# Latent attention stage: the identity with the input, first weights in one pack, head maps built on GpSimd, masks behind the scores

## The chip, the cores and the metric

The kernel runs on the eight cores of one Trainium2 chip. Each core computes one of eight sequences by itself, with the same program and the same weights. The metric is the device time of one execution in microseconds, that of the slowest core.

## The reference, cut to what matters

A decoder of four layers, on 128 tokens of 128 features. Every layer has a self part, a cross part over a context and a feed-forward part, each behind a layer norm and added to the residual. The change lies in the very first part, a causal attention with 16 heads of 8 features that works in a latent space of 32:

```
h = layernorm(x)
q, k, v = split(h @ c_attn_w.T + c_attn_b)          # 16 heads of 8
q_l, k_l, v_l = q @ q2l.T + b, k @ kv2l.T + b, v @ kv2l.T + b   # 8 -> 32, the same map for every head
q_l, k_l = rope(q_l), rope(k_l)                     # x*cos + swapped(x)*sin
q_l = q_l @ wqk.T + b
y = softmax(causal(q_l @ k_l.T / sqrt(32))) @ v_l
x = x + (heads(y @ l2o.T + b)) @ cproj.T + b
```

The context's keys and values for the four cross parts are computed ahead, when an engine has time.

## The kernel before

Everything is written out by hand, engine by engine. A stage is a set of five functions (`vector`, `scalar`, `gpsimd`, `tensor` and the loads), each a straight list of instructions with waits on semaphores, and an engine runs the lists of all stages one behind the other. The order in the code is the order on the engine. What an engine has finished is counted in `pe_done`, `act_done`, `vec_done` and `pool_done`, and `loaded[pack]` tells that a pack of weights has landed. Weights are laid out on the host in packs, one DMA for each, issued by SP (input, then packs, then the big later ones) and by ScalarE (the first two).

The first stage is `latent_stage`. Heads are held in four groups (rounds) of four slots. TensorE first multiplies zeros (`fill`, 512 columns each) while the input is under way, then turns the normalised tile with the identity (L242). It builds `mixed`, the product of the latent value map and the output map (L728); makes queries (L733) and keys (L735); joins `mixed` to the value weights (L739) and to the biases (L741, L744); turns the context (L747); and brings queries and keys to the latent space with `rope`, four times four products on row groups of 32 (L718): `q_first` and `q_second` are the query's map with its swapped form, `k_lat` and `k_swap` the key's. VectorE adds the biases and multiplies by the tables of cosines and sines (L659), and adds the key's two parts (L663). After two small fills comes the product of the values (L757), then `wqk` on the turned queries (L762, the map step).

Scores are taken twice. L775 makes them with a query in each row, whose smallest value is found by VectorE (L491) and split in two bf16 halves by GpSimd (L472, L474); L406 makes them with a key in each row, and L417 subtracts the minimum from these (the shift) before ScalarE's exponentials (L460). Both are built on top of a mask product that writes the causal mask into the bank first: `by_key_masks` (L387) and `by_key_turned_masks` (L391), four products of 512 columns each. L424 and L432 then sum and weigh, L788 is the output product, and the next stage's layer norm begins on VectorE (L200).

Of the kernel before, what the change touches and what calls it, by code (L numbers as in the profile page):

```python
# [70 lines left out]
FILLS = dict(turned=1, ropes=2, recurrence=3, rstd=1, scaled=1, start=9, norm=7, lines=3, mask=3, q=2, score0=0, score1=0, score2=0, turn0=0, turn1=0,  # L71
# [24 lines left out]
def build(nc, packs, rows_dram, x_dram, ctx_dram, out_dram, order):  # L96
    with ExitStack() as stack:
# [30 lines left out]
        residual, context, normed, after_ln = (sb(x, [128, D]) for x in ("residual", "context", "normed", "after_ln"))  # L128
# [25 lines left out]
        ident, slot_mask = W("C", "identity"), W("C", "slot")  # L154
# [68 lines left out]
        def residual_copy(act, s, source):  # L223
            act.wait_ge(vec_done, V.after(f"{s}.xn"))
            act.copy(residual[:], source).then_inc(act_done, A.step(f"{s}.residual"))
# [18 lines left out]
        def start_sum(pe, s, n, bias_row=None, more=()):  # L244
# [3 lines left out]
            pe.matmul(out_bank(n), ident, residual[:], start=True, stop=False)  # L248
# [151 lines left out]
        def by_key_tensor(pe, s, query, key, table, masked=False, early_sum=None):  # L400
# [4 lines left out]
            def scores(g, j):  # L405
                pe.matmul(scores_of(g)[:, j], key(g, j), query(g, j), start=not masked and j == 0, stop=False,  # L406
                          skip_group_check=True)
# [32 lines left out]
            if early_sum is not None:  # L440
                pe.wait_ge(pool_done, G.after(f"{s}.residual"))
                pe.wait_ge(vec_done, V.after(f"{s}.lowest0"))
                pe.matmul(out_bank(early_sum), ident, residual[:], start=True, stop=False)
# [33 lines left out]
        def residual_bias(pool, s, pack, name, engine_done, ready):  # L477
# [3 lines left out]
            pool.tensor_tensor(residual[:], residual[:], W(pack, name), ALU.add).then_inc(  # L481
# [142 lines left out]
        def latent_stage():  # L624
            s, n = "L0a", new_stage()
            k_lat, k_swap, q_first, q_second, q_map = (scratch[:, j] for j in range(5))
            mixed, joined, value_bias, map_bias = scratch[:, 5, 0:LAT], scratch[:, 6, 0:128], small[:, 4:5], small[:, 5:6]
            qk = [scratch[:, 7, 0:128], scratch[:, 7, 128:256]]
            tiles = {"q_first": q_first, "q_second": q_second, "k_lat": k_lat, "k_swap": k_swap}
# [6 lines left out]
            k_bank, context_bank, mixed_bank = psum[:, 2, 0:128], psum[:, 4, 0:128], psum[:, 5, 0:LAT]  # L636
            first_q_bank, map_bank, bias_bank = psum[:, 3, 0:128], bank(0), psum[:, 5, 511:512]
            joined_banks, value_bank = psum[:, ROUNDS:2 * ROUNDS, 256:256 + LAT], psum[:, 4, 384:512]

            def vector(vec):  # L640
# [6 lines left out]
                ln_vector(vec, s, residual[:], lambda e: e.wait_ge(loaded["x"], 16))  # L647
# [20 lines left out]
            def scalar(act):  # L668
                act.dma_start(weights["Q"][:], packs["Q"]).then_inc(loaded["Q"], 16)
                act.dma_start(weights["U"][:], packs["U"]).then_inc(loaded["U"], 16)  # L670
                ln_scalar(act, s)
                act.wait_ge(loaded["C"], 16)
# [9 lines left out]
                act.wait_ge(pe_done, P.after("contextT"))  # L682
                act.copy(joined.rearrange("p (g c) -> p g c", g=ROUNDS), joined_banks).then_inc(
                    act_done, A.step(f"{s}.joined"))
                act.activation(value_bias, bias_bank, ACT.Identity, bias=W("Q", "l2o_b")).then_inc(
                    act_done, A.step(f"{s}.value_bias"))
                act.copy(contextT[:], context_bank).then_inc(act_done, A.step("contextT"))
# [8 lines left out]
                    act_done, A.step(f"{s}.q_map"))  # L696
                by_key_scalar(act, s)
# [3 lines left out]
            def gpsimd(pool):  # L701
# [5 lines left out]
                for p in packs_with_context:  # L707
                    last = pool.memset(values[p][:], 0.0)
# [3 lines left out]
                pool.wait_ge(loaded["C"], 16)  # L712
                ahead_pool(pool, act_done, A, "L0", s)

            def rope(pe, name):
                for g in range(ROUNDS):
                    part = slice(LAT * g, LAT * g + LAT)
                    last = pe.matmul(rope_banks(name)[:, g], W("R", name, part=part), qk[name[0] == "k"][part],  # L718
# [3 lines left out]
            def tensor(pe):  # L722
                pe.wait_ge(vec_done, V.after("zeros16"))
                fill(pe, bank(6), FILLS["start"])
                pe.wait_ge(loaded["C"], 16)
                ln_tensor(pe, s, 0)
                pe.wait_ge(loaded["U"], 16)
                pe.matmul(mixed_bank, W("U", "lat_k"), W("U", "l2o", 0, LAT), start=True, stop=True).then_inc(  # L728
                    pe_done, P.step(f"{s}.mixed"))
                fill(pe, bank(4), FILLS["turned"])  # L730
                pe.wait_ge(loaded["Q"], 16)
                pe.wait_ge(vec_done, V.after(f"{s}.xnT"))
                pe.matmul(first_q_bank, W("Q", "wq"), normedT, start=True, stop=True).then_inc(  # L733
                    pe_done, P.step(f"{s}.q"))
                pe.matmul(k_bank, W("Q", "wk"), normedT, start=True, stop=True).then_inc(pe_done, P.step(f"{s}.k"))  # L735
                pe.wait_ge(act_done, A.after(f"{s}.mixed"))
                for g in range(ROUNDS):
                    part = slice(LAT * g, LAT * g + LAT)
                    pe.matmul(joined_banks[:, g], W("U", "wv", part=part), mixed[part], start=True, stop=True,  # L739
                              skip_group_check=True)  # L740
                pe.matmul(bias_bank, W("U", "l2o"), W("Q", "k_lat_b"), start=True, stop=False, skip_group_check=True)  # L741
                for g in range(ROUNDS):
                    part = slice(LAT * g, LAT * g + LAT)
                    pe.matmul(bias_bank[part], mixed[part], W("U", "v_b", part=part), start=False, stop=True,  # L744
                              skip_group_check=True)
# [1243 lines left out]
```

## Time and profile before

| | |
|---|---|
| median of three runs | 210.21 us (210.18 to 211.03) |
| the profiled execution | 210.12 us |
| its span on the slowest core (core 2) | 208.3 us |
| spans of the eight cores | 205.6 to 208.3 us |
| TensorE busy on core 2 | 193.3 us (93%) |
| VectorE, ScalarE, GpSimd busy | 99.3, 83.3, 29.4 us |

The profile shows one execution, on the core that took longest. All stages stand one behind the other, so a busy share of the whole says little about the first 23 us, in which the stage of the change lies. TensorE's busy time holds the fills, which compute nothing. The span runs from the first to the last instruction of a core; the time of the execution has 1.82 us around it.

### The profile page before, as it was taken

What the parts mean: (1) busy time and instruction counts of PE and PEld (TensorE: products, weight loads), DVE (VectorE), ACT (ScalarE), POOL (GpSimd) and SP (SyncE); (2) the same over time, 40 slices, a digit from 0 to 9 for tenths busy, and PEclk for the clock granted to TensorE, in tenths of its full rate; (3) what the DMA queues carried; (4) which work ended last, traced back from release to release, by engine and by line L of the source; (5) the groups of instructions that cost most, each with busy time, mean ns of one, the idle gap of its engine ahead of it and who ended that gap; (6) DMA issues with size and microseconds to landing.
All of it is one profiled execution on the core that took longest, in us unless ns stands there. A gap on an engine that the chain in (4) does not pass through costs nothing.

```text
span 208.3 us, 5757 instructions; the slowest of 8 cores (205.6 to 208.3 us)
## 1 busy us (share of the span) xinstructions
PE 193.3 (93%) x2492; PEld 101.6 (49%) x2492; DVE 99.3 (48%) x282; ACT 83.3 (40%) x295; POOL 29.4 (14%) x72
## 2 busy tenths in 40 slices
PE   7999999999897899999999999999999998998973
PEld 2748666865483343333334333333574373854431
DVE  2167363647555733500704997000714955336654
ACT  3224525885145362333332333333555451519230
POOL 5002239069220001000001000000300000100000
PEclk9999999999999999999999999999999999999999
DMA  6992000499300000000000000000000000000000
GB/s 117 269 311 92 3 0 3 156 327 269 164 3 0 0 3 0 3 3 3 0 3 5 5 0 3 3 3 0 3 3 0 0 0 3 0 3 0 0 0 14
DMA packets 2191, 9.24 MB, mean 44 GB/s; under 512 B 243, under 2 KB 1267, under 8 KB 1779
## 3 DMA queue, kind: packets, MB, share of 16 engines
q1 hardware_dynamic: 1878, 8.55, 13.5%
q8 instruction: 19, 0.31, 0.7%
q10 hardware_dynamic: 288, 0.33, 0.6%
q14 instruction: 6, 0.05, 0.1%
HBM read 8.82 MB, written 0.07 MB: 43 GB/s over the span
## 4 chain that ended last, share of the span: by engine, by line
PE 80%; DVE 10%; ACT 3%; issue 3%; DMA 1%; POOL 1%; DVEq 0%; POOLq 0%
PE psum L236 16%; PE psum L1463 15%; PE psum L230 7%; PE psum L417 5%; PE psum L1700 3%; PE psum L424 2%; PE psum L397 2%; PE psum L406 2%; DMA residual<-in_x 1%; PE psum L265 1%; PE psum L1710 1%; PE psum L432 1%; PE psum L242 1%; DVE normed L206 1%; PE psum L1682 1%
## 5 line engine op out<-in xcount | busy, mean ns | idle before, releaser
L236 PE MATMUL psum<-zeros 128*32 128x320 bf16 x250 | 54.0, 297 | 0.0
L1442 ACT ACTIVATE scratch<-psum 128x1 f32<-128x1 f32 x128 | 21.9, 171 | 48.2 <-PE psum L1463 47.6
L1463 PEld LDWEIGHTS psum<-scratch,weights_L 128*32 128x32 f32 x1016 | 20.0, 108 | 43.2 <-ACT scratch L1442 42.5
L230 PE MATMUL psum<-zeros 128*128 128x512 bf16 x133 | 36.2, 399 | 1.0 <-DVE zeros L641 1.0
L1463 PE MATMUL psum<-scratch,weights_L 128*32 128x1 f32 x1016 | 30.8, 181 | 2.0
L230 PEld LDWEIGHTS psum<-zeros 128*128 128x128 bf16 x133 | 13.1, 104 | 15.0 <-issue 4.1
L460 ACT ACTIVATE probs<-psum 128x512 f32<-128x512 f32 x20 | 11.1, 598 | 19.0 <-PE psum L417 19.0
L186 ACT ACT_TABLE_LOAD x12 | 15.4, 1283 | 1.8 <-PEq L1985 1.6
L236 PEld LDWEIGHTS psum<-zeros 128*32 128x32 bf16 x250 | 15.5, 96 | 0.0
L491 DVE TENSOR_REDUCE lowest<-psum 128x4 f32<-128x512 f32 x20 | 12.5, 684 | 6.1 <-PE psum L397 4.1
L417 PE MATMUL psum<-minus,lowest 128*128 128x128 bf16 x160 | 11.1, 220 | 0.2 <-POOL lowest L474 0.2
L593 POOL TENSOR_TENSOR key_blocks_L<-keysT_L,weights_C 128x512 f32<-128x512 f32 x4 | 4.2, 1038 | 49.3 <-DVE keysT_L L580 29.6
L417 PEld LDWEIGHTS psum<-minus,lowest 128*128 128x128 bf16 x160 | 9.0, 98 | 2.1 <-POOL lowest L474 0.5
L217 ACT ACTIVATE log_var<-moments,ln_eps 128x1 f32<-128x1 f32 x11 | 3.2, 294 | 15.9 <-DVE moments L202 15.4
L472 POOL CAST lowest<-lowest 128x4 bf16<-128x4 f32 x15 | 2.8, 188 | 40.6 <-DVE lowest L491 39.4
L1700 PE MATMUL psum<-weights_M,normedT_padded 128*128 128x512 f32 x16 | 7.4, 604 | 0.0
L341 ACT ACTIVATE probs<-psum,lowest 128x128 f32<-128x128 f32 x16 | 5.6, 377 | 3.4 <-DVE lowest L355 3.4
L933 DVE COPY raw_qT<-psum 128x120 f32<-128x120 f32 x1 | 0.3, 282 | 13.3 <-PE psum L910 13.3
L424 PE MATMUL psum<-probs,sum_blocks 128*32 128x128 f32 x160 | 6.3, 276 | 0.0
L469 POOL TENSOR_SCALAR lowest<-lowest,rstd_wide 128x4 f32<-128x4 f32 x3 | 0.9, 298 | 35.4 <-DVE lowest L491 35.4
L206 DVE TENSOR_SCALAR normed<-psum,moments,rstd 128x128 f32<-128x128 f32 x9 | 3.7, 410 | 4.5 <-ACT rstd L219 4.5
L200 DVE BATCH_NORM_STATS2 stats<-psum 128x6 f32<-128x128 f32 x9 | 2.7, 300 | 6.1 <-PE psum L896 2.3
(412 smaller groups left out, 290.0 us busy)
## 6 DMA issues: line engine op xcount, KB each, us to landing
weights_L<-in_L SPq DMA_DIRECT2D x1, 2369.0 KB, 11.4
weights_M<-in_M SPq DMA_DIRECT2D x1, 2248.0 KB, 18.6
weights_X<-in_X SPq DMA_DIRECT2D x1, 1153.0 KB, 12.8
weights_L<-in_L SPq DMA_DIRECT2D x1, 613.0 KB, 9.7
weights_X<-in_X SPq DMA_DIRECT2D x1, 527.0 KB, 8.0
weights_L<-in_L SPq DMA_DIRECT2D x1, 448.0 KB, 13.1
weights_R<-in_R SPq DMA_DIRECT2D x1, 256.0 KB, 5.8
weights_V<-in_V SPq DMA_DIRECT2D x1, 224.0 KB, 6.4
```

Of the source, the lines that this page charges most:

```text
L186: act.preload_act_table_set(name)
L206: vec.tensor_scalar(normed[:], source, moments[:, 0:1], rstd[:], ALU.subtract, ALU.mult).then_inc(vec_done, V.step(f"{s}.xn"))
L230: pe.matmul(target, zeros16[:], over_slots(zeros16[:])[:, 0:target.shape[-1] // T], start=True, stop=True)
L236: pe.matmul(psum[32 * j:32 * j + 32, n, 0:5 * 64], zeros16[:, 0:32], zeros16[:, 0:64].unsqueeze(1).broadcast_to([128, 5, 64]), start=True, ...
L341: last = act.activation(probs[:, g, j], score_bank(g, j), ACT.Exp, bias=lowest[:, h:h + 1], scale=-1.0, accum_out=sums[:, h:h + 1])
L417: last = pe.matmul(scores_of(g)[:, j], lowest16[:, part, h:h + 1].broadcast_to([128, T]), minus16[:], start=False, stop=part == 1, skip_gr ...
L424: last = pe.matmul(psum[LAT * j:LAT * j + LAT, 2, 0:128], sum_blocks[:, LAT * g:LAT * g + LAT], probs[:, g, j], start=g == 0, stop=g == RO ...
L460: act.activation(probs[:, g].rearrange("p j k -> p (j k)"), bank(TURNED[g]), ACT.Exp, scale=-1.0).then_inc(act_done, A.step(f"{s}.exp{g}"))
L491: vec.tensor_reduce(lowest[:, SLOTS * g:SLOTS * g + SLOTS], slots(bank(g)), AXIS_X, ALU.min).then_inc(vec_done, V.step(f"{s}.lowest{g}"))
L1442: act.activation(states[:, t:t + 1], bank(2)[:, t:t + 1], ACT.Tanh).then_inc(state_made, 1)
L1463: last = pe.matmul(psum[32 * j:32 * j + 32, 2, t:t + 1], W("L2", "wh", 32 * j, 32), states[:, t - 1:t], start=False, stop=True, skip_group ...
L1700: pe.matmul(hidden_bank(e), normedT, W("M2", "experts", e * 2 * EH, 2 * EH), start=False, stop=True).then_inc(pe_done, P.step(f"{s}.hidden ...
```

## The change

In words, by engine:

- Loads. SP's first DMA brings the input and the identity in one tile `residual_and_identity` of 256 columns; the separate pack `C` is gone. ScalarE's first DMA is `Q` with what was `Q` and `U` (with a narrower `l2o`), 553 columns, and its second is `R`, now 134 columns: the query's and the key's map for one head and the two small masks of `C`. On SP follow `L0`, `V0` and only then the context. The four ready-made rope matrices (512 columns) are no longer loaded.
- GpSimd builds them: two products of a broadcast map and the slot mask, 256 columns each (L724, L729), between the clears of the value tables.
- TensorE: one fill fewer at the start; the bias product becomes four products of 32 columns ahead of the keys (L758); keys ahead of queries; the turn of the context goes behind the first three masks (L799); the query ropes come ahead of the values, which come ahead of the key ropes; three small fills in place of two. The four turned masks leave their place ahead of the scores: two stand behind the first scores (L392), and two between the shifts (L412).
- ScalarE: a copy of the first bias (L689); the value bias adds to it; the copy of the turned context goes behind the query map.

```diff
-    "C": [("identity", 128), ("slot", SLOTS), ("less", 2)],
-          ("k_swap_b", 1), ("wqk_b", 1), ("l2o_b", 1)],
-    "U": [("lat_k", 128), ("l2o", ROUNDS * LAT), ("wv", D), ("v_b", 1)],
-    "R": [("q_first", 128), ("q_second", 128), ("k_lat", 128), ("k_swap", 128)],
+          ("k_swap_b", 1), ("wqk_b", 1), ("l2o_b", 1),
+          ("lat_k", 128), ("l2o", LAT), ("wv", D), ("v_b", 1)],
+    "R": [("q_maps", 2 * LAT), ("k_maps", 2 * LAT), ("slot", SLOTS), ("less", 2)],
...
-FILLS = dict(turned=1, ropes=2, recurrence=3, rstd=1, scaled=1, start=9, norm=7,
+FILLS = dict(turned=1, ropes=3, recurrence=3, rstd=1, scaled=1, start=8, norm=7,
...
+        residual_and_identity = sb("residual_and_identity", [128, D + 128])
+        residual, ident = residual_and_identity[:, 0:D], residual_and_identity[:, D:D + 128]
...
             def shift(g):
+                if late_mask is not None and g not in masked:
+                    pe.matmul(bank(TURNED[g]), late_mask[:], over_slots(ident16[:]), start=False, stop=False,
+                              skip_group_check=True)
...
                 act.wait_ge(pe_done, P.after(f"{s}.mixed"))
                 act.copy(mixed, mixed_bank).then_inc(act_done, A.step(f"{s}.mixed"))
+                act.wait_ge(pe_done, P.after(f"{s}.bias_first"))
+                act.activation(bias_first, bias_bank, ACT.Identity, bias=W("Q", "l2o_b")).then_inc(
+                    act_done, A.step(f"{s}.bias_first"))
...
-                for p in packs_with_context:
+                for p in packs_with_context[:2]:
+                    pool.memset(values[p][:], 0.0)
+
+                pool.wait_ge(loaded["R"], 16)
+                pool.tensor_tensor(
+                    head_maps[:, 0:256].rearrange("p (j m l) -> p j m l", j=SLOTS, m=2),
+                    W("R", "q_maps").rearrange("p (m l) -> p m l", m=2).unsqueeze(1).broadcast_to([128, SLOTS, 2, LAT]),
+                    slot_mask.unsqueeze(2).unsqueeze(3).broadcast_to([128, SLOTS, 2, LAT]), ALU.mult).then_inc(
+                    pool_done, G.step(f"{s}.q_maps"))
...
+                pe.wait_ge(pool_done, G.after(f"{s}.q_maps"))
                 pe.wait_ge(act_done, A.after(f"{s}.q"))
                 rope(pe, "q_first")
                 rope(pe, "q_second")
-                pe.wait_ge(act_done, A.after("contextT"))
+                pe.wait_ge(act_done, A.after(f"{s}.value_bias"))
+                pe.matmul(value_bank, normedT, joined, start=True, stop=True, skip_group_check=True).then_inc(
+                    pe_done, P.step(f"{s}.v"))
+                fill(pe, bank(6)[:, 256:512], FILLS["ropes"])
+                pe.wait_ge(pool_done, G.after(f"{s}.k_maps"))
+                pe.wait_ge(act_done, A.after(f"{s}.v"))
                 rope(pe, "k_lat")
                 rope(pe, "k_swap")
...
                 pe.wait_ge(vec_done, V.after(f"{s}.k_swap"))
-                by_key_turned_masks(pe, causal16, range(ROUNDS))
+                pe.wait_ge(loaded["ctx"], 16)
+                pe.transpose(context_bank, context[:], ident).then_inc(pe_done, P.step("contextT"))
...
+                by_key_turned_masks(pe, causal16, (0, 1))
+                pe.wait_ge(act_done, A.after("contextT"))
...
-                sync.dma_start(residual[:], x_dram).then_inc(loaded["x"], 16)
-                sync.dma_start(weights["C"][:], packs["C"]).then_inc(loaded["C"], 16)
-                sync.dma_start(context[:], ctx_dram).then_inc(loaded["ctx"], 16)
-                sync.dma_start(weights["R"][:], packs["R"]).then_inc(loaded["R"], 16)
+                sync.dma_start(residual_and_identity[:], x_dram).then_inc(loaded["x"], 16)
                 sync.dma_start(weights["L0"][:], packs["L0"]).then_inc(loaded["L0"], 16)
                 sync.dma_start(weights["V0"][:], packs["V0"]).then_inc(loaded["V0"], 16)
+                sync.dma_start(context[:], ctx_dram).then_inc(loaded["ctx"], 16)
```

On TensorE, from the turn of the normalised tile to the map step (L762 before, L792 now), the program stood so; `scratch` holds `mixed`, the queries and keys and the turned tiles, and `weights_R` the rope matrices:

```order
L242 MATMUL psum<-weights_C,normed 128x128
L728 MATMUL psum<-weights_U 128x32
L230 MATMUL psum<-zeros16 128x512
L733 MATMUL psum<-normedT_padded,weights_Q 128x128
L735 MATMUL psum<-normedT_padded,weights_Q 128x128
L739 MATMUL psum<-scratch,weights_U 128x32 x4
L741 MATMUL psum<-weights_Q,weights_U 128x1
L744 MATMUL psum<-weights_U,scratch 32x1 x4
L747 MATMUL psum<-weights_C,context 128x128
L718 MATMUL psum<-scratch,weights_R 128x128 x16
L230 MATMUL psum<-zeros16 128x256 x2
L757 MATMUL psum<-scratch,normedT_padded 128x128
```

and stands now (the first L744 rows are the query ropes, the second the key ropes):

```order
L243 MATMUL psum<-residual_and_identity,normed 128x128
L754 MATMUL psum<-weights_Q 128x32
L758 MATMUL psum<-weights_Q 32x1 x4
L231 MATMUL psum<-zeros16 128x512
L763 MATMUL psum<-normedT_padded,weights_Q 128x128
L764 MATMUL psum<-normedT_padded,weights_Q 128x128
L769 MATMUL psum<-scratch,weights_Q 128x32 x4
L773 MATMUL psum<-weights_Q,scratch 32x1 x4
L744 MATMUL psum<-scratch 128x128 x8
L782 MATMUL psum<-scratch,normedT_padded 128x128
L231 MATMUL psum<-zeros16 128x256 x3
L744 MATMUL psum<-scratch 128x128 x8
```

The full bias product and the context's turn have left this stretch, four narrow products have come in ahead of the keys, and the value product with the small fills now parts the two halves of the ropes.

On TensorE, around the scores, the program stood so (L387 and L391 are masks, L775 and L406 scores, L417 the shifts):

```order
L387 MATMUL psum<-causal16,ident16 128x512 x3
L391 MATMUL psum<-ident16,causal16 128x512 x4
L387 MATMUL psum<-causal16,ident16 128x512
L775 MATMUL psum<-scratch 128x128 x16
L406 MATMUL psum<-scratch 128x128 x16
L443 MATMUL psum<-residual,weights_C 128x128
L417 MATMUL psum<-minus16,lowest16 128x128 x32
```

and stands now:

```order
L388 MATMUL psum<-causal16,ident16 128x512 x3
L799 MATMUL psum<-residual_and_identity,context 128x128
L388 MATMUL psum<-causal16,ident16 128x512
L806 MATMUL psum<-scratch 128x128 x16
L392 MATMUL psum<-ident16,causal16 128x512 x2
L407 MATMUL psum<-scratch 128x128 x16
L447 MATMUL psum<-residual_and_identity 128x128
L421 MATMUL psum<-minus16,lowest16 128x128 x16
L412 MATMUL psum<-ident16,causal16 128x512
L421 MATMUL psum<-minus16,lowest16 128x128 x8
L412 MATMUL psum<-ident16,causal16 128x512
L421 MATMUL psum<-minus16,lowest16 128x128 x8
```

Four mask products have moved from ahead of the first scores to behind them, two in one piece and two among the shifts, and the context's turn has taken a place between the other masks.

## Rows read from the trace of the kernel before

**Rows 1.** The spans of cores 2 and 3, and their granted TensorE clock.

```profile
core 2: 208.3 us, clock 0.999
core 3: 206.8 us, clock 0.991
```

**Rows 2.** Start of the next stage's layer norm, core 2, then core 3 (timeline: start, duration).

```profile
23.25 0.30 DVE L200 BATCH_NORM_STATS2 stats<-psum 128x6 f32<-128x128 f32 x1 [0.58 <-PE psum L788]
...
21.82 0.30 DVE L200 BATCH_NORM_STATS2 stats<-psum 128x6 f32<-128x128 f32 x1 [0.58 <-PE psum L788]
```

**Rows 3.** The chain that ended last, core 2: start, duration, what.

```profile
0.72 3.12 DMA residual<-in_x
...
4.97 0.36 DVE normed L206
...
8.16 0.52 PE psum L741 x2
...
8.89 0.41 PE psum L747
9.29 2.02 PE psum L718 x32
11.32 0.54 PE psum L230 x2
11.85 0.43 PE psum L757 x2
12.28 1.56 PE psum L762 x4
13.84 0.75 PE psum L387 x3
14.60 0.86 PE psum L391 x4
...
15.68 1.10 PE psum L775 x32
...
18.09 2.27 PE psum L417 x32
```

**Rows 4.** The same chain on core 0, from its ropes to its map step.

```profile
7.60 0.70 PE psum L718 x16
...
9.96 1.08 PE psum L762 x4
```

**Rows 5.** The fills at the start, timeline of core 2.

```profile
0.97 4.02 PE L230 MATMUL psum<-zeros 128*128 128x512 bf16 x9 [0.97 <-DVE zeros L641]
```

**Rows 6.** Core 1, 9.22 to 13.80: busy engines, granted clock (PEclk), DMA share, GB/s.

```profile
9.22:13.80 4.58, 4.58 (x27) 1.85 (x20) 3.25 (x5) 1.15 (x3) 0.42 (x1) 0.75 1.00 302
```

**Rows 7.** First loads on core 2: KB and us to landing; then two issues (start, duration).

```profile
weights_U<-in_U ACTq DMA_DIRECT2D x1, 192.5 KB, 4.2
...
weights_Q<-in_Q ACTq DMA_DIRECT2D x1, 132.0 KB, 3.3
weights_C<-in_C SPq DMA_DIRECT2D x1, 67.0 KB, 3.6
...
1.15 0.43 SPq L1772 DMA_DIRECT2D weights_C<-in_C  x1
1.15 0.45 ACTq L670 DMA_DIRECT2D weights_U<-in_U  x1
```

**Rows 8.** GpSimd on core 2, timeline: last clears, first sum, first product of 512 columns.

```profile
1.61 2.01 POOL L708 MEMSET values_L<- 128x544 f32 x4
...
9.49 0.45 POOL L481 TENSOR_TENSOR residual<-residual,weights_V 128x128 f32<-128x128 f32 x1 [5.87 <-DMA weights_V<-in_V]
...
23.99 1.04 POOL L593 TENSOR_TENSOR key_blocks_L<-keysT_L,weights_C 128x512 f32<-128x512 f32 x1 [4.77 <-ACT keysT_L L577]
```

**Rows 9.** VectorE's sums behind the ropes, timeline of core 2.

```profile
10.60 1.41 DVE L659 SCALAR_TENSOR_TENSOR scratch<-psum,weights_Q,weights_L 128x512 f32<-128x512 f32 x2 [2.55 <-PE psum L718]
...
14.13 0.69 DVE L663 TENSOR_TENSOR scratch<-scratch 128x512 f32<-128x512 f32 x1
```

More of the change, by code:

```diff
@@ L67 @@
 WIDTH = {pack: sum(w for _, w in parts) for pack, parts in COLUMNS.items()}
-FILLS = dict(turned=1, ropes=2, recurrence=3, rstd=1, scaled=1, start=9, norm=7, lines=3, mask=3, q=2, score0=0, score1=0, score2=0, turn0=0, turn1=0,
+FILLS = dict(turned=1, ropes=3, recurrence=3, rstd=1, scaled=1, start=8, norm=7, lines=3, mask=3, q=2, score0=0, score1=0, score2=0, turn0=0, turn1=0,
              weigh0=2, turn2=0, weigh1=0, turn3=2, step=2, experts=4, logits=1, memory=2, waves=6,
@@ L405, in scores @@
             def scores(g, j):
-                pe.matmul(scores_of(g)[:, j], key(g, j), query(g, j), start=not masked and j == 0, stop=False,
+                pe.matmul(scores_of(g)[:, j], key(g, j), query(g, j), start=g not in masked and j == 0, stop=False,
                           skip_group_check=True)
             def shift(g):
+                if late_mask is not None and g not in masked:
+                    pe.matmul(bank(TURNED[g]), late_mask[:], over_slots(ident16[:]), start=False, stop=False,
+                              skip_group_check=True)
                 if g < ROUNDS - 1:
@@ L696, in scalar @@
                     act_done, A.step(f"{s}.q_map"))
+                act.wait_ge(pe_done, P.after("contextT"))
+                act.copy(contextT[:], context_bank).then_inc(act_done, A.step("contextT"))
                 by_key_scalar(act, s)
@@ L731, in tensor @@
-                pe.wait_ge(loaded["Q"], 16)
+                for g in range(ROUNDS):
+                    part = slice(LAT * g, LAT * g + LAT)
+                    last = pe.matmul(bias_bank[part], W("Q", "l2o"), W("Q", "k_lat_b"), start=True, stop=True,
+                                     skip_group_check=True)
+                last.then_inc(pe_done, P.step(f"{s}.bias_first"))
+                fill(pe, bank(7), FILLS["turned"])
                 pe.wait_ge(vec_done, V.after(f"{s}.xnT"))
+                pe.matmul(k_bank, W("Q", "wk"), normedT, start=True, stop=True).then_inc(pe_done, P.step(f"{s}.k"))
@@ L740, in tensor @@
                               skip_group_check=True)
-                pe.matmul(bias_bank, W("U", "l2o"), W("Q", "k_lat_b"), start=True, stop=False, skip_group_check=True)
                 for g in range(ROUNDS):
                     part = slice(LAT * g, LAT * g + LAT)
-                    pe.matmul(bias_bank[part], mixed[part], W("U", "v_b", part=part), start=False, stop=True,
-                              skip_group_check=True)
-                pe.wait_ge(loaded["ctx"], 16)
-                pe.transpose(context_bank, context[:], ident).then_inc(pe_done, P.step("contextT"))
+                    last = pe.matmul(bias_bank[part], mixed[part], W("Q", "v_b", part=part), start=True, stop=True,
+                                     skip_group_check=True)
@@ L748, in tensor @@
+                last.then_inc(pe_done, P.step(f"{s}.bias"))
                 pe.wait_ge(vec_done, V.after(f"{s}.k"))
-                pe.wait_ge(loaded["R"], 16)
+                pe.wait_ge(pool_done, G.after(f"{s}.q_maps"))
                 pe.wait_ge(act_done, A.after(f"{s}.q"))
@@ L889, in tensor @@
                     by_key_tensor(pe, s, lambda g, j: qT[LAT * g:LAT * g + LAT],
-                                  lambda g, j: keys[LAT * g:LAT * g + LAT, j], table, mask is not None,
+                                  lambda g, j: keys[LAT * g:LAT * g + LAT, j], table, range(ROUNDS) if mask is not None else (),
                                   n if o_b else None)
@@ L1403, in vector @@
             def vector(vec):
-                ln_vector(vec, s, residual[:], lambda e: e.wait_ge(vec_done, V.after(f"{before}.out")))
+                ln_vector(vec, s, residual, lambda e: e.wait_ge(vec_done, V.after(f"{before}.out")))
                 take_turned(vec, s)
@@ L1446, in gpsimd @@
                 ahead_pool(pool, vec_done, V, "L3", f"{s}3")
[L1448 removed]
+            row_less = W("R", "less", part=slice(0, 3))
             def tensor(pe):
```

98 lines of the change are left out of this document (47 added, 51 removed).

## The prediction

> **What bounds the kernel now.** I read the spans of the cores first. The time is that of the slowest of eight cores: core 2 needs 208.3 us, core 3, the next, only 206.8 [rows 1]; the profiled execution took 210.12, so 1.82 us lie around the span, and the median of the runs is 0.09 above it. Then I looked for where the cores part. The layer norm of the stage behind the latent stage starts at 23.25 us on core 2 and at 21.82 on core 3 [rows 2], the last of the other seven. What is left of the span behind it is 208.3 - 23.25 = 185.05 on core 2 and 206.8 - 21.82 = 184.98 on core 3. So the cores differ in the latent stage alone, and the time of the kernel is 185.05 + 1.82 us plus the end of this stage on the worst core. The change touches little but this stage; the identity operand only has another address afterwards.
>
> The chain of waits of core 2 [rows 3] shows one DMA (the input, landing at 3.84), the layer norm, and from the turn of the normalised tile on nothing but TensorE until the scores and far behind them. TensorE itself is the bound there, and it is slow: the sixteen rope products, each two passes, take 2.02 us. On core 0 half of them take 0.70 us with a wait inside, and the map step (L762) takes 1.08 us against 1.56 [rows 4]. A mask of 512 columns takes 0.86 / 4 = 0.215 us at 14.60, which is the 2.4 GHz level; the nine fills at the start lasted 4.02 us for as many columns each [rows 5], 0.43 to 0.45 us, the 1.2 GHz level. The column of the granted clock gives 1.00 for core 2 throughout, but before its first entry the record says nothing, and the durations decide: core 2 ran at 1.2 GHz up to some point inside L762. Core 1 had a mean granted clock of 0.75 between 9.22 and 13.80 [rows 6], so it was at the lower level for half of that stretch. The path that decides is therefore that of a core which stays at 1.2 GHz up to the map step, and I make the sum on core 2.
>
> **The start.** Input and identity become one DMA of 128 KB where the input was 64 KB. The queue's first item decides everything behind it: core 2 waited for the input, not for the identity, since the normalised tile was ready at 5.33 [rows 3] while the pack with the identity, issued at 1.15 and landing 3.6 us later, was there at 4.75 [rows 7]. So the merge takes away no wait of this execution and adds bytes ahead of the layer norm. Nearest rows: the Q pack of 132 KB, issued with the input, landed 3.3 us after issue against 3.12 for the input [rows 3, 7], which gives +0.18 us; and if the pair lands only when the separate identity did, 4.75 against 3.84, it is +0.91. The Q pack beside it also doubles (277 KB), so I take +0.45, nearer to the first. The rule that the transfer time is a fixed 2 us plus the bytes over 436 GB/s (the Trainium skill, "DMA: Bandwidth & Descriptors", section "Anatomy of one DMA") would give +0.15 for the 64 KB more, an estimate, and the total 209.7; no run here shows the pair alone. One fill fewer costs nothing: nine ended at 5.0 [rows 5] and the layer norm at 5.33.
>
> **From the turn to the map step**, at 1.2 GHz on core 2 [rows 3]. The bias product with the full matrix (L741, 0.52) becomes four products of 32 columns of the array each, ahead of the keys; they cost between nothing and 0.52, and as they load as much in all but in narrow pieces I take 0.25, half: -0.27. The turn of the context (L747, 0.41) leaves this part: -0.41. The fill behind the ropes grows from two to three pieces: 0.54 becomes 0.81, +0.27. The key ropes now wait for the copy of the values: the value product ends at about 10.5, the copy by ScalarE takes 0.3 with its start, and the fills run to 11.3, so this wait is covered here. With the start, the map begins at 12.28 + 0.45 - 0.27 - 0.41 + 0.27 = 12.32, practically where it stood, and the clock finds the same work at the same time.
>
> The head maps on GpSimd: one product of 256 columns between L481 (128 columns, 0.45) and L593 (512, 1.04) [rows 8], about 0.65. Their pack is 67 KB, second on ScalarE's queue, behind a Q pack that is smaller than the Q and U packs together were. The second item there was issued at 1.15 and landed 4.2 later, at 5.35 [rows 7]. So the query maps are there at about 6.0 and the key maps at 6.7, while TensorE comes to the ropes at 9.29 + 0.45 - 0.27 - 0.41 = 9.06 and to the key ropes at 11.3. Even a pack 3 us later than that would be hidden. VectorE: the two query rope sums (1.41) start at about 10.2 and end before the map at 12.32; the key ones end at 12.4 + 1.41 + 0.69 = 14.5 [rows 9], ahead of the scores as they come out below. The tables and the value pack move up in SP's queue; the context falls behind them and is wanted only at 14.6 (below).
>
> **From the map to the scores.** Map to 13.86 (13.84 and 0.02), three masks 0.75, the turn of the context now at the upper level (0.41 becomes some 0.26), last mask 0.22: scores at 15.09 against 15.68, 0.59 earlier. This is the four turned masks gone (-0.86) and the turn come in (+0.26).
>
> **Behind the scores** the masks come back. Two stand directly behind them, +0.43 on TensorE ahead of the transposed scores. Two stand between the shifts. The shift block takes 2.27 us [rows 3] for 32 products of 128 columns; at 0.215 / 4 = 0.054 each they need 1.73, so 0.54 us of the block is waiting for the row minima, and four masks fill that: 4 x 0.215 - 0.54 = +0.32. If they do not meet the waits it is +0.86. The waits recur about 0.6 us apart, one for each minimum, so most is met; I take +0.35. The copy of the turned context, now behind the query map on ScalarE, is wanted by TensorE only then, over 1 us later.
>
> **Sum:** -0.59 + 0.35 = -0.24 on the span of core 2: 208.06, and 210.12 - 0.24 = **209.9 us**. With +0.18 at the start the work before the rise is 0.27 earlier, of which about half is lost again because the rise does not move: 209.75. With +0.91: 210.1. With unmet waits behind the scores: 210.4. Own range 209.6 to 210.4.
>
> **Rivals.** *The pack is later still* (chance 0.20): both transfers of the first instant double, and the input lands at or behind 4.75. For it: the identity pack's landing; against: the Q pack's. Half of each further 0.1 us goes to the end: 210.1 to 210.4, no change.
>
> *No core stays at the lower level that long* (0.15): then a core like core 3 is the slowest. For it: seven cores end this stage by 21.82 already, and a small shift of work can move a core from one kind to the other. Against: from the end of eight fills at about 4.4 (0.97 and 8 x 0.43) to a turn near 5.9 TensorE has a longer pause than before, which does not help the clock up. 185.05 + 21.82 - 0.24 + 1.82 = 208.45.
>
> *The clock rises later* (0.13; the slower side): the pause before the turn and the fewer columns before the scores keep a core at 1.2 GHz through the masks. It decides once the rise comes after 15.0. Then the rest of the map costs 0.2 more, three masks 0.65, turn and mask 0.37, the scores up to 0.9 (they are as many passes as the ropes, 1.10 against 2.02) and the two masks 0.43: +1.2 by the start of the scores, +2.5 in all: 211 to 212.4. It gets fed if GpSimd is late. Its first arithmetic instruction stood idle for 5.87 us, put down to the value pack [rows 8], so a start-up as long as that could hide there: two of the four clears of the value tables now stand ahead of it, so it would start from 2.6, and 2.6 + 5.87 + 0.65 = 9.1. Core 2 (9.06) would hardly feel it, but a core at 2.4 GHz, like core 0 with its ropes at 7.60 [rows 4] and half of the same shifts, would come there near 7.7 and stand 1.4 us. The Trainium skill ("GPSIMD Engine Reference", section "Instruction dispatch") has such a cost, about 6 us for the first call of freshly loaded code, without a row of its own; by it the maps would come at 9.25, an estimate, and the slowest core 0.2 later.
>
> **How the numbers follow.** Likeliest case 0.52, rivals 0.20, 0.15 and 0.13. A measurement of this kernel tells about 0.5% from no change, that is 209.16 and 211.26. Faster: the second rival and 0.03 of the first case's tail, 0.18. Slower: the part of the third above 211.26, 0.10. Within: 0.72. The range 208.6 to 211.2 holds the first two cases and leaves out most of the second rival's lower and the third's upper part, 0.2.
>
> **What would show it.** The input's landing against 3.84; the turn 1.6 us behind it; on the slowest core the map near 12.3 and scores near 15.1; no wait for GpSimd ahead of the ropes; the two masks and then shifts without a wait; 185.05 us behind the next layer norm's start. It is wrong if the slowest core has no stretch at 1.2 GHz in this stage, or one that reaches the scores, or if the ropes wait for the maps.

## The result: slower by 0.7%, and the profile after

The changed kernel took 211.8 us (median of 14 runs) against 210.32 for the kernel before on the same chips, a ratio of 1.0073 with a 95% interval of 1.0053 to 1.0094. The forecast was 209.9, with a range up to 211.2. Ratios here and below leave out executions in which the cores of one die were disturbed; the times are medians of all executions, and without the disturbed ones only that of a_combined moves by more than 0.01 (208.22 to 207.95).

The spans come first again; core 0 is the slowest now, and core 2, last before [rows 1], is the only one of the eight below 206 us:

```profile
core 0: 209.9 us, clock 1.000
core 1: 208.3 us, clock 0.984
core 2: 205.5 us, clock 1.000
core 3: 208.7 us, clock 0.999
```

The chain that ended last, core 0 (start, duration, what), against [rows 3]:

```profile
0.72 3.80 DMA residual_and_identity<-in_x
...
6.60 0.27 PE psum L754 x2
6.87 0.22 PE psum L758 x8
...
9.28 1.17 PE psum L744 x16
10.44 0.72 PE psum L782 x2
11.17 0.64 PE psum L231 x3
11.81 1.17 PE psum L744 x16
12.98 1.91 PE psum L792 x4
14.88 1.18 PE psum L388 x3
16.07 0.11 PE psum L799
...
16.39 1.10 PE psum L806 x32
17.49 0.54 PE psum L392 x2
18.03 1.10 PE psum L407 x32
...
19.55 0.89 PE psum L421 x16
20.45 0.22 PE psum L412
20.66 0.45 PE psum L421 x8
21.11 0.22 PE psum L412
21.32 0.45 PE psum L421 x8
```

The map step (L792) took 1.91 us where core 2 took 1.56 before, and 1.08 is its price at 2.4 GHz; the three masks behind it still took 1.18 instead of 0.75. So this core ran at 1.2 GHz until inside those masks. What stands ahead of the turn is in the timeline of TensorE (start, duration; in brackets the idle time ahead), of core 0 after:

```profile
0.97 3.59 PE L231 MATMUL psum<-zeros 128*128 128x512 bf16 x8 [0.97 <-DVE zeros L649]
6.15 0.45 PE L243 MATMUL psum<-residual_and_identity,normed 128*128 128x128 f32 x1 [1.58 <-DVE normed L207]
```

and of core 2 before:

```profile
0.97 4.02 PE L230 MATMUL psum<-zeros 128*128 128x512 bf16 x9 [0.97 <-DVE zeros L641]
5.46 0.45 PE L242 MATMUL psum<-weights_C,normed 128*128 128x128 f32 x1 [0.47 <-DVE normed L206]
```

The pause grew from 0.47 to 1.58 us. A core that had come up early shows the other effect: core 1 was granted 2.4 GHz by 4.0, fell, and stayed at 1.2 GHz through ropes, map and masks (busy engines, then the granted clock, DMA share and GB/s):

```profile
4.00:7.20 3.20, 2.01 (x30) 1.50 (x32) 1.34 (x5) 1.73 (x8) 0.11 (x1) 1.00 0.90 189
7.40:14.00 6.60, 6.20 (x43) 3.32 (x44) 3.51 (x5) 1.37 (x5) 2.26 (x5) 0.50 0.97 303
14.20:23.10 8.90, 8.84 (x176) 7.04 (x175) 4.58 (x13) 3.14 (x8) 1.16 (x6) 1.00 0.18 64
```

Core 2 alone kept the upper level; its map step takes 1.08 us. (That of core 7 takes 1.08 too, but starts at 13.10, behind ropes of 1.24 us a half: this core came up just ahead of it.) The next layer norm on core 0 starts at 24.66 [rows 2]:

```profile
24.66 0.30 DVE L201 BATCH_NORM_STATS2 stats<-psum 128x6 f32<-128x128 f32 x1 [0.58 <-PE psum L821]
```

From slowest core to slowest core the span's +1.6 us is: start of the layer norm 3.86 to 4.55, +0.69; from there to the map step +0.01; map to scores +0.01 (3.41, before 3.40); scores to the next layer norm +0.70 (8.34, before 7.64, from the first score in the timeline); behind it +0.19 (209.9 - 24.66 = 185.24, before 185.05). Together 1.60.

**Theory to be tested.** The larger first loads bring the input later; TensorE stands still for over a microsecond between the fills and the turn; so cores fall to 1.2 GHz, or never left it, and stay there until the masks. **Rivals.** The new order behind the turn, poorer in full products, keeps the clock down; the late start costs only itself; the moved masks are the loss.

### The profile page after: what moved, and what is told of

It reads as the page before. It is cut to its first block, busy times and chain, and to the rows that moved or that the text cites. A ratio compares the mean times of both kernels' runs of the same rounds, so it can differ in the third digit from the quotient of the medians.

```text
span 209.9 us, 5769 instructions; the slowest of 8 cores (205.5 to 209.9 us)
## 1 busy us (share of the span) xinstructions
PE 193.2 (92%) x2496; PEld 101.5 (48%) x2498; DVE 99.3 (47%) x282; ACT 83.7 (40%) x296; POOL 30.6 (15%) x74
## 4 chain that ended last, share of the span: by engine, by line
PE 80%; DVE 10%; ACT 3%; issue 3%; DMA 2%; POOL 1%; DVEq 0%; POOLq 0%
PE psum L237 16%; PE psum L1496 14%; PE psum L231 7%; PE psum L421 4%; PE psum L1733 3%; PE psum L428 2%; PE psum L398 2%; PE psum L407 2%; DMA residual_and_identity<-in_x 2%; PE psum L266 1%; PE psum L1743 1%; PE psum L436 1%; PE psum L744 1%; PE psum L243 1%; DVE normed L207 1%
## 5 line engine op out<-in xcount | busy, mean ns | idle before, releaser
L231 PE MATMUL psum<-zeros 128*128 128x512 bf16 (+1 forms) x133 | 36.0, 398 | 1.5 <-DVE zeros L649 1.0
L597 POOL TENSOR_TENSOR key_blocks_L<-keysT_L,weights_R 128x512 f32<-128x512 f32 x4 | 4.2, 1038 | 49.9 <-DVE keysT_L L584 29.6
L510 DVE TENSOR_TENSOR resultT<-psum,inversesT 128x128 f32<-128x128 f32 x4 | 1.2, 292 | 9.8 <-PE psum L436 9.8
```

Source lines behind the costliest of these rows:

```text
L231: pe.matmul(target, zeros16[:], over_slots(zeros16[:])[:, 0:target.shape[-1] // T], start=True, stop=True)
```

## The experiments

The table holds one profiled execution of each kernel (first four columns) and the timed runs. "b" kernels are the kernel before with an edit, "a" kernels the changed one. Pause: start of the turn less the end of the last fill. A map step over 1.08 us marks a core that was at 1.2 GHz in it; one that came up just ahead is not counted. The runs were made on several chips; each ratio is to executions of the kernel before on the same chip, whose medians were 210.03 to 210.32, so times of different rows differ by up to 0.3 us for that alone.

| kernel | layer norm starts, median of cores | pause, median | cores with a map step over 1.08 us | next layer norm, last core | time, us | ratio to before [95%] |
|---|---|---|---|---|---|---|
| before | 3.38 | 0.05 | 5 | 23.25 | 210.32 | |
| after | 4.43 | 1.56 | 6 | 24.66 | 211.80 | 1.0073 [1.0053, 1.0094] |
| b_big_loads | 4.48 | 1.25 | 6 | 24.07 | 211.45 | 1.0079 [1.0046, 1.0112] |
| b_merged_input | 3.55 | 0.43 | 4 | 23.50 | 210.30 | 1.0015 [0.9990, 1.0039] |
| a_input_alone | 3.75 | 0.92 | 4 | 23.74 | 210.54 | 1.0038 [1.0013, 1.0062] |
| a_small_first | 3.23 | 0.37 | 2 | 23.07 | 209.99 | 1.0007 [0.9984, 1.0030] |
| b_fills8 | 3.41 | 0.59 | 5 | 23.25 | 210.01 | 1.0025 [0.9998, 1.0053] |
| a_fills9 | 4.20 | 0.81 | 4 | 24.90 | 210.89 | 1.0071 [1.0038, 1.0104] |
| a_fills12 | 4.05 | none | 0 | 21.30 | 208.33 | 0.9943 [0.9916, 0.9970] |
| b_fills11 | 3.19 | none | 0 | 21.36 | 208.20 | 0.9948 [0.9916, 0.9981] |
| b_masks_late | 3.29 | 0.05 | 1 | 23.57 | 210.25 | 1.0006 [0.9978, 1.0035] |
| b_fills11_two | 3.36 | none | 0 | 21.43 | 208.24 | 0.9955 [0.9920, 0.9990] |
| a_combined | 3.85 | 0.22 | 0 | 20.71 | 208.22 | 0.9940 [0.9903, 0.9977] |
| a_combined12 | 3.80 | none | 0 | 21.08 | 208.35 | 0.9940 [0.9911, 0.9969] |

**a_input_alone**: input and identity apart again, each with a semaphore of its own.

```diff
...
-                sync.dma_start(residual_and_identity[:], x_dram).then_inc(loaded["x"], 16)
+                sync.dma_start(residual, x_dram[:, 0:D]).then_inc(loaded["x"], 16)
+                sync.dma_start(ident, x_dram[:, D:D + 128]).then_inc(loaded["I"], 16)
```

> The changed kernel, with input and identity as two DMAs of 64 KB again, the input first. Late start: the merged transfer is what made the layer norm begin at 4.43 us (median of the cores) where it began at 3.39; apart, it begins near 3.4 to 3.6 again, and the time falls by about that much, to some 211.0 us. Clock: the pause of TensorE between the last fill and the turn gets shorter too (the fills end at 4.56), more cores keep the upper level, and the time falls by more than the start gives, to 210.3 or below. Rival, the query pack: it is the 277 KB beside the input that holds it up; then the layer norm still begins at 4.2 or later and the time stays at 211.8.

210.54 us: against the kernel before on the same chip (210.04) the loss is 0.50 us where it was 1.48, by the ratio 0.4% where it was 0.7%; neither 210.3 nor 211.0 was met. The layer norm only returned to 3.75, not 3.39. So the merge is a part, and the query pack of 277 KB beside it another: input and identity, 64 KB each, now land 3.1 us after their issue (median of the two; core 1, KB and us to landing), where each took 2.5 on that core before, and the layer norm there starts at 3.75 instead of 3.27.

```profile
weights_Q<-in_Q ACTq DMA_DIRECT2D x1, 276.5 KB, 3.3
residual_and_identity<-in_x SPq DMA_DIRECT2D x2, 64.0 KB, 3.1
```

**a_fills12**: four more fills.

```diff
-FILLS = dict(turned=1, ropes=3, recurrence=3, rstd=1, scaled=1, start=8, ...
+FILLS = dict(turned=1, ropes=3, recurrence=3, rstd=1, scaled=1, start=12, ...
```

> The changed kernel, with twelve fills at the start where it has eight; they end at about 6.1 us on a core at 1.2 GHz, when the turn is due, so they cost at most 0.2 us there. Clock: most of the loss comes from the pause before the turn, in which a core that was up falls and one that was not up stays down for two or three more steps; with the pause filled the cores are at 2.4 GHz through the ropes and the map, and the time is 210.3 us or below. Late start alone: fills change nothing but the wait, 211.8 to 212.0.

208.33 us, 0.6% below the kernel before where the changed kernel is 0.7% above it, though its loads and its input (4.05) are the late ones. The chain of its slowest core, 3, where the fills run up to the turn:

```profile
0.97 5.30 PE psum L231 x12
6.28 0.29 PE psum L243
...
8.36 0.73 PE psum L744 x16
9.09 0.42 PE psum L782 x2
...
9.95 0.73 PE psum L744 x16
...
10.78 1.08 PE psum L792 x4
11.86 0.76 PE psum L388 x3
```

and the same core in one stretch behind it, at the upper level throughout:

```profile
7.00:21.30 14.30, 13.99 (x244) 10.25 (x240) 8.44 (x19) 5.41 (x15) 3.43 (x11) 1.00 0.60 190
```

Ropes of 0.73 for 1.17, a map of 1.08 for 1.91. That the late start costs only itself, or that the order keeps the clock down, would have left 211.8: neither is the whole account.

**b_merged_input**: of the change only the one DMA for input and identity.

```diff
-    "C": [("identity", 128), ("slot", SLOTS), ("less", 2)],
+    "C": [("slot", SLOTS), ("less", 2)],
...
-                sync.dma_start(residual[:], x_dram).then_inc(loaded["x"], 16)
+                sync.dma_start(residual_and_identity[:], x_dram).then_inc(loaded["x"], 16)
```

> The kernel before, with input and identity in one DMA of 128 KB and nothing else of the change; nine fills. Late start by the merge: the layer norm begins at 4.0 to 4.4 us where it began at 3.39, and the time rises by 0.6 to 1.0 (210.9 to 211.3), by more where the clock falls in the longer pause. Rival, the query pack: the merge alone gives no more than 0.2 us, 210.3 to 210.5.

The rival was right: 210.30, the layer norm 0.17 us later. Alone, the merge costs no more than about what the forecast's lower bound said; kernels with the same small loads differ by 0.22 among themselves (3.19 to 3.41), and the ratio does not tell it from no change.

**b_masks_late**: of the change only the moved masks.

```diff
-                by_key_turned_masks(pe, causal16, range(ROUNDS))
...
+                by_key_turned_masks(pe, causal16, (0, 1))
...
-                by_key_tensor(pe, s, latent(q_map), latent(k_lat), values["self"], True, n)
+                by_key_tensor(pe, s, latent(q_map), latent(k_lat), values["self"], (0, 1), n, causal16)
```

> The kernel before, with the four turned masks where the changed kernel has them and nothing else of the change. By its products: 0.86 us less ahead of the scores (up to 1.7 where the core is still at 1.2 GHz), and 0.70 us more from the scores to the next layer norm (8.34 against 7.64 in the changed kernel), so 210.1 us or a little below. Rival, the masks feed the clock: without 2048 columns of full products ahead of the scores a core comes up later, and the time is 210.6 or more.

210.25, no change. Ahead of the scores 0.6 us are gone (2.25 from map to scores at 2.4 GHz, before 2.84), behind them 0.70 have come on the slowest core, up to 0.9 on others. Seven cores kept the clock in this stage; one did not, and it sets the time:

```profile
core 2: 205.8 us, clock 0.996
core 3: 208.6 us, clock 0.999
```

So the masks' move shows no part in the loss.

**b_fills11**, the kernel before with eleven fills for nine:

```diff
-FILLS = dict(turned=1, ropes=2, recurrence=3, rstd=1, scaled=1, start=9, ...
+FILLS = dict(turned=1, ropes=2, recurrence=3, rstd=1, scaled=1, start=11, ...
```

> The kernel before, with eleven fills at the start in place of nine (ending at 5.7 us on a core at 1.2 GHz, where the turn comes at 4.7 to 5.5), and nothing of the change. Clock: the kernel before loses to the same cause as the changed one, on fewer cores; with no core left at 1.2 GHz behind the turn every core reaches the next layer norm by 20.4 to 21.0 us, and the time is 20.8 + 185.1 + 1.8 = 207.7, at most 208.3. Rival, the pause of the changed kernel is its own affair, since the kernel before has only 0.3 to 0.5 us there: no change, 210.0 to 210.5.

208.20: the kernel before lost to the same low clock, on fewer cores. Its slowest core, 4, stands at 2.4 GHz from 7 us on, as a_fills12's does:

```profile
7.00:21.30 14.30, 13.83 (x237) 9.90 (x237) 8.44 (x19) 4.97 (x13) 1.61 (x7) 1.00 0.67 216
```

More fills do two things: they close a pause, and they carry products of 512 columns up to the turn or past it. Core 1 of the kernel before shows that the pause is not everything. Its fills ended at 4.88 and the turn began at 4.88, at the upper level (0.30); it fell all the same [rows 6] and was at 1.2 GHz for part of the map:

```profile
4.88 0.30 PE L242 MATMUL psum<-weights_C,normed 128*128 128x128 f32 x1
...
10.59 1.50 PE L762 MATMUL psum<-scratch,weights_V 128*64 128x512 f32 x4
```

With eleven fills the map takes 1.08 on all eight cores. Which of the two effects of a fill holds the clock up, no run separates.

**b_fills8**, the same line with `start=8`.

> The kernel before, with eight fills at the start in place of nine: the one fill that the change takes away, alone. Clock: the fills end 0.43 us earlier, more cores miss the early rise or fall behind the turn, and the time rises by 0.4 to 1.0 us, to 210.5 to 211.0. Rival, one fill more or less is covered by the wait for the input: 210.0 to 210.3, no change.

The rival was right: 210.01, where the kernel before took 210.10 on the same chip. With the small loads one fill less does not show in the median, though the ratio leaves up to 0.5% open; the pause (0.59) stays short.

**a_fills9**, the changed kernel with `start=9`.

> The changed kernel with nine fills, the number of the kernel before. Clock: one more fill shortens the pause from about 1.6 to 1.2 us, and some cores come up early that did not; 210.8 to 211.4 us, between the changed kernel (211.8) and the one with twelve fills (208.3). If the one fill taken away were the whole cause: 210.3 or below. If only the later input counts: 211.8.

210.89, in the range of the clock theory, but this decides nothing: the ratio, 1.0071, is that of the changed kernel (1.0073), and the executions spread from 210.18 to 212.47. So a gain from the ninth fill is not shown. In its profile core 0 lost time in a later stage too (last section).

**b_big_loads**: the kernel before with both of the change's first loads, and nothing else of it.

```diff
+          ("k_swap_b", 1), ("wqk_b", 1), ("l2o_b", 1),
+          ("lat_k", 128), ("l2o", ROUNDS * LAT), ("wv", D), ("v_b", 1)],
...
-                act.dma_start(weights["U"][:], packs["U"]).then_inc(loaded["U"], 16)
...
+                sync.dma_start(residual_and_identity[:], x_dram).then_inc(loaded["x"], 16)
```

> The kernel before with the first two loads of the change alone: input and identity in one DMA, and the packs Q and U in one (324 KB, where the changed kernel's is 277); nine fills, TensorE's order as before. Loads, through the clock: both first transfers have grown, the layer norm begins at 4.2 to 4.7 us as in the changed kernel (4.43), TensorE pauses for over 1 us ahead of the turn, and the time is 211.0 to 211.8. Rival, it is the new order behind the turn that keeps the clock down: the later start costs only itself on the cores that are late, 210.3 to 210.8.

211.45, as forecast by the loads: with TensorE's order, masks and ropes of the kernel before, two loads (the query pack even larger, 324 KB) make the whole loss, a ratio of 1.0079. Core 5, the turn with the idle time ahead of it (timeline), then the stretch behind (windows):

```profile
6.49 0.30 PE L244 MATMUL psum<-residual_and_identity,normed 128*128 128x128 f32 x1 [1.88 <-DVE normed L208]
```

```profile
4.20:7.40 3.20, 1.21 (x7) 0.55 (x6) 1.12 (x4) 1.17 (x6) 0.00 (x0) 1.00 0.91 216
7.60:14.20 6.60, 6.60 (x63) 4.52 (x61) 2.61 (x5) 1.42 (x6) 0.45 (x1) 0.50 0.98 296
```

How the loss splits is another question. Core 5 is the last here and takes 24.07 - 6.49 = 17.58 us from its turn to the next layer norm; core 2, the last of the kernel before, took 23.25 - 5.46 = 17.79 [rows 2]. The last core was at 1.2 GHz in both kernels, for about as long, and here it began 1.03 us later. What grew is the number of such cores: six take over 17 us for this stretch, seven in the changed kernel, one in the kernel before. How much of the loss is the later start of a core that is at 1.2 GHz anyway, and how much the greater number of such cores, is not separated.

**a_small_first**: the mirror image, the changed kernel with the input alone and Q and U apart again (R on SP).

```diff
+    "U": [("lat_k", 128), ("l2o", LAT), ("wv", D), ("v_b", 1)],
...
-                act.dma_start(weights["R"][:], packs["R"]).then_inc(loaded["R"], 16)
+                act.dma_start(weights["U"][:], packs["U"]).then_inc(loaded["U"], 16)
...
+                sync.dma_start(residual, x_dram[:, 0:D]).then_inc(loaded["x"], 16)
+                sync.dma_start(ident, x_dram[:, D:D + 128]).then_inc(loaded["I"], 16)
+                sync.dma_start(weights["R"][:], packs["R"]).then_inc(loaded["R"], 16)
```

> The changed kernel with small first loads: the input alone, and the query and key weights apart from the other weights again (132 and 145 KB); eight fills, TensorE's order as in the change. Loads: the layer norm begins at 3.3 to 3.5 us as before (3.39), where it began at about 3.7 with the input alone and the query pack still at 277 KB; the pause is as short as in the kernel before with eight fills, which took 210.01; so 209.8 to 210.2. Rival, the order: 210.5 as with the input alone, or more.

209.99: all of the loss is gone with the loads, and everything else of the change, kept, neither gains nor loses.

**b_fills11_two**: b_fills11 with two masks ahead of the scores and two between the shifts.

```diff
...
-                by_key_turned_masks(pe, causal16, range(ROUNDS))
+                by_key_turned_masks(pe, causal16, (0, 1))
...
```

> The kernel before with eleven fills, two turned masks ahead of the scores and two between the shifts; nothing else of the change. The masks by their products at 2.4 GHz: 0.43 us less ahead of the scores, and the shifts as long as before but for 0.1 to 0.3 us, since the waits for the minima take them in (scores to layer norm 7.64 before, 7.90 in the combined kernel): 0.15 to 0.35 us below eleven fills alone (208.2), so 207.9 to 208.05. Rival: the minima now come later by what is saved, 208.2.

208.24, as b_fills11; the rival was right. The profile has 0.43 us less from map to scores on every core, and behind them 0.25 more at the least, 0.37 at the median core and 0.96 on the slowest: what the masks give ahead of the scores is taken back behind them.

**a_combined**: the edit of a_input_alone, `start=11`, and the masks of groups 0 and 1 ahead of the scores.

> The changed kernel with the input alone in the first DMA, eleven fills, and two of the four turned masks ahead of the scores again, the other two between the shifts. Clock: every core is at 2.4 GHz from the turn on. The input gives some 0.4 us against the kernel with twelve fills, and the two masks that no longer part the two blocks of scores 0.65 - 0.43 = 0.2: 207.7 us. Rival, the start is not what ends last any more: 208.3, as with twelve fills alone. If the fills no longer do: 210 or above.

208.22, between the expectation and its rival. In the profile no core is late, and its stage is the shortest of all (20.71); half of the executions take 207.5 to 208.0, the others 208.5 and more. Without masks between them the two blocks of scores take 1.10 and 0.89 again (core 4, the chain):

```profile
12.88 1.10 PE psum L807 x32
13.98 0.89 PE psum L407 x32
```

**a_combined12**, a twelfth fill:

> The combined kernel (input alone, two masks ahead of the scores again) with twelve fills in place of eleven. With eleven, five of ten executions took 207.5 to 208.0 and the others 208.5 and more, so in those a core still missed the upper level; the twelfth fill reaches the turn on nearly every core, and the median is 207.7 to 207.9. Rival: the fill delays the turn by what it wins, 208.2.

208.35: the expectation failed. In its profile all cores pass the stage by 21.08, but core 5 ends at 207.6, since it was at 1.2 GHz in a much later one:

```profile
157.00:160.20 3.20, 3.20 (x4) 1.27 (x5) 2.42 (x12) 0.68 (x3) 0.00 (x0) 0.50 0.00 0
```

So in this execution, with the first stage in order, what was lost lies elsewhere. Five kernels, of either order of work, stand at 208.2 to 208.35 with ratios of 0.9940 to 0.9955, and the runs do not tell them apart: the gain is that of the fills, and needs nothing of the change.

## Why the prediction was wrong, point by point

**The bound** was read rightly: the slowest core's latent stage decides, 185.05 us lay behind it before and 185.24 after, and from the turn on TensorE hardly waits there.

**The start** (+0.45, bounds 0.18 and 0.91) was mis-sized: +0.69 between the slowest cores, +1.05 between the medians. The merge by itself is +0.17 (b_merged_input), the larger query pack with the input alone +0.37 (a_input_alone), both together +0.67 to +1.10 in the four kernels that have both (a_fills12, a_fills9, after, b_big_loads). That the two add up to more than their sum is likely, but with a scatter of 0.22 not shown. The estimate of +0.15 for the 64 KB more, worked out from the Trainium skill ("DMA: Bandwidth & Descriptors", section "Anatomy of one DMA"), is near the merge alone; that section gives its formula for transfers issued by GpSimd, and these are issued by SP. With the pack on the other queue grown too, the measured +0.67 to +1.10 decides. The rule that DMAs issued by different engines run on the same 16 DMA engines and interleave (the Trainium skill, the same page, section "Issuing engines are not separate DMA queues") fits that: a load on ScalarE's queue delayed one on SP's.

**The fill taken away** shows no cost by itself (b_fills8). But the wait that was to cover it is TensorE's pause, and that was counted as free.

**The clock** is the step that failed: "the map begins at 12.28 + 0.45 - 0.27 - 0.41 + 0.27 = 12.32, practically where it stood, and the clock finds the same work at the same time". The map began at 12.98, with the clock down for all of it, and map to scores took 3.41 us where the sum had 15.09 - 12.32 = 2.77. That is 0.64 of the 1.84 us between the forecast -0.24 and the measured +1.60, the largest part; the others are the start (0.24), the turn to the map (0.42), the work behind the scores (0.35) and the rest of the span (0.19). The rival that named this had a chance of 0.13; its time, 211 to 212.4, is what came. Half of its reason fits the runs, the pause before the turn: with it longer by the loads alone more cores were at 1.2 GHz (b_big_loads), with it filled none (a_fills12). It is not the whole reason (b_fills11). The other half, fewer columns ahead of the scores, did not show (b_masks_late, a_small_first), nor did GpSimd, by which it was to be fed.

**From the turn to the map**, -0.41 forecast (without the start), +0.01 measured. The bias product gave 0.52 - 0.22 = 0.30 (0.27 forecast) and the context 0.41, as said. But the two halves of the ropes, parted, take 2 x 1.17 for 2.02, +0.32, and the value product behind them 0.72 for 0.43, +0.29; the fill added 0.10 (0.27 forecast). These 0.61 us were in no term: the row gave sixteen ropes in one piece, and I took half of it for half of the work. In "TensorEngine Tiling (Array Packing)", section "Key Properties", the Trainium skill says that a change of tiling mode drains TensorE; the trace is in keeping with it, with 0.32 us more for the ropes in two pieces and 0.29 on the full product between them.

**Behind the scores**, +0.35 forecast, +0.70 measured. The two masks between the shifts are free, as hoped: the block takes 2.23 us with them, 2.27 before [rows 3]. The two between the blocks of scores cost 0.54 where 0.43 was put, and the second block, 0.89 in the chain before, takes 1.10 behind them, +0.21. Here too full products part 32-row ones.

**GpSimd** was hidden: 0.61 us each (0.65 forecast). R landed at 6.95 instead of the 5.35 forecast, and the query ropes at 9.28 still did not wait. Core 0 after, then core 0 with the input alone:

```profile
7.05 0.61 POOL L724 TENSOR_TENSOR scratch<-weights_R 128x256 f32<-128x256 f32 x1 [4.41 <-DMA weights_R<-in_R]
```

```profile
4.59 0.61 POOL L724 TENSOR_TENSOR scratch<-weights_R 128x256 f32<-128x256 f32 x1 [1.94 <-DMA weights_R<-in_R]
```

A start-up of 5.87 us is excluded: in the second kernel the product started 1.94 us behind the last clear, as soon as its pack was there. The cost of about 6 us that the Trainium skill puts on the first call of freshly loaded code ("GPSIMD Engine Reference", section "Instruction dispatch") is not met here.

## What to carry to other kernels

A wait ahead of a chain of small products is not free because "TensorE waits anyway". With eight or nine products of zeros ahead of the turn every profile has a core at 1.2 GHz in the next 7 us; with eleven or twelve none has (five kernels). With eight cores, one that misses the upper level sets the time. When a transfer at the head of a kernel grows, count every load in flight beside it, and then what TensorE does until it lands. Products on 32 rows cost what the row says only while they stand together; each place where full products part them cost 0.1 to 0.3 us here.

## What the runs showed of the hardware that was not expected

By the median of the cores the pause orders the times: none gave 208.2 to 208.35 us, 0.05 to 0.6 gave 210.0 to 210.3, 0.8 to 0.9 gave 210.5 to 210.9, 1.25 to 1.56 gave 211.45 to 211.8 (a_combined, 0.22 and 208.22, stands apart). Core by core it does not. Core 4 of a_combined (first view) paused for 1.05 us and stayed at 2.4 GHz; core 2 of a_small_first (second view) did not pause at all, was busy for 12.33 us of the 12.33 between 0.97 and 13.30, and took the 1.2 GHz times from its first fill to its map:

```profile
5.92 0.30 PE L243 MATMUL psum<-residual_and_identity,normed 128*128 128x128 f32 x1 [1.05 <-DVE normed L207]
...
10.29 1.08 PE L792 MATMUL psum<-scratch,weights_V 128*64 128x512 f32 x4
```

```profile
4.54 0.45 PE L243 MATMUL psum<-residual_and_identity,normed 128*128 128x128 f32 x1
...
11.50 1.98 PE L793 MATMUL psum<-scratch,weights_V 128*64 128x512 f32 x4
```

A fall also happens in other stages: in the profile of a_fills9 core 0 passed this stage at 23.61 and still ended at 210.1, since it was at 1.2 GHz here as well:

```profile
159.60:162.90 3.30, 3.30 (x5) 1.24 (x5) 2.40 (x12) 0.69 (x3) 0.00 (x0) 0.50 0.00 0
```

At one level of the clock the change's order is shorter: from the turn to the next layer norm a_fills12 takes 14.88 us (median of cores), b_fills11 15.49. The later turn, 5.98 against 5.51, takes back most of these 0.6 us. Why one core misses the upper level and its neighbour, with the same pause, does not was not settled.
